# State sums through one 96-row product, mixing in plain F32, all convolution on VectorE, the first layer norm on ScalarE

### Which function is being tuned?

```python
def _forward(x, w_norm, W_in, w_conv, dt_bias, A_log, W_h2i, W_out):   # x is layer-normed
    xn = x * rsqrt(mean(x * x) + EPS) * w_norm
    proj = einsum('bld,td->blt', xn, W_in)          # z, xi, dt, Bm, Cm
    xi = silu(causal_depthwise_conv(xi, w_conv))    # 4 taps
    dt = softplus(dt + dt_bias)
    dA = exp(dt * -exp(A_log))
    u = (dt * xi.reshape(b, l, H, D_HEAD).mean(-1))[..., None] * Bm
    # for each token t: h = dA_t * h + u_t;  y_t = sum over the 16 states of h * C_t
    y = einsum('blh,ih->bli', y, W_h2i) * silu(z)
    return einsum('bli,di->bld', y, W_out) + x

x = x + layernorm(_forward(layernorm(x), ...))
x = x + layernorm(moe(layernorm(x), ...))           # router, shared and routed experts
```

### Which lines change?

The sum over states becomes a product of its own: two plain F32 products with a 0/1 matrix give y for 16 heads, three times over, in rows 0, 32 and 64 of a 96-row tile. ScalarE copies that tile as F32R (the high part), VectorE overwrites rows 32 to 47 with the low part, and one pass against a 96-row weight tile (high, high, low part of W_h2i) gives each chunk of the spread. The mixing takes the gated tile and W_out in plain F32, without splits. GpSimd keeps only the split of the projection weights and of 16 rows of W_h2i here: the convolution goes to VectorE, the first layer norm's output to ScalarE, and the larger part of the step size (ReLU of dt plus bias) goes from VectorE to ScalarE. On TensorE the last two projections come after the first state sum. The constants grow by 192 columns.

```diff
+YB = (0, 7)
...
+    head = np.arange(YK) % 32
+    for r in range(R):
+        c[:, C_SUM + YK * r:C_SUM + YK * (r + 1)] = (r * P + p[:, None]) // N == head[None, :]
...
+        wh_sb = sb("wh_sb", [P, DI])
+        wh3 = sb("wh3", [P, DI], F32R)
+        wo_sb = sb("wo_sb", [P, CI, D])
+        yk = sb("yk", [P, T], F32R)
...
-            for i in range(NT):
-                pool.wait_ge(nmr_ready, i // HI + 1)
-                g.tensor_scalar(xl_sb[:, i, :], x_sb[:, i, :], rstd[:, i:i + 1], nmr[:, i:i + 1], ALU.mult, ALU.add)\
-                    .then_inc(ln_ready, 1)
-
-            for n, (full, high, low, loaded) in enumerate(((wh_sb, wh_high, wh_low, wh_loaded),
-                                                           (wo_sb, wo_high, wo_low, wo_loaded))):
-                pool.wait_ge(loaded, 16)
-                g.tensor_copy(high[:], full[:]).then_inc(mixw_high_ready, 1)
-                pool.wait_ge(mixw_high_ready, n + 1)
-                g.tensor_tensor(out=low[:], in0=full[:], in1=high[:].bitcast(F32), op=ALU.subtract)\
-                    .then_inc(mixw_ready, 1)
-
-            steps = 0
-            pool.wait_ge(zeroed, 16 * SETS * (2 * T // P // 4 + 1))
-            for h, c in POOL_CONV:
-                pool.wait_ge(xi_ready, CI * h + c + 1)
-                s = slice(HT * h, HT * (h + 1))
-
...
-            def mixed_low(h, first, last):
-
-                s = slice(HT * h, HT * (h + 1))
-                for c in range(first, last):
-                    pool.wait_ge(cv_high_ready, CI * h + c + 1)
-                    nc.gpsimd.tensor_tensor(out=cv_low[:, c, s], in0=cv_sb[:, c, s],
-                                            in1=cv_high[:, c, s].bitcast(F32), op=ALU.subtract).then_inc(cv_low_ready, 1)
-
-            mixed_low(0, 0, CI)
-            mixed_low(1, 0, 2)
+            pool.wait_ge(wh_loaded, 16)
+            g.tensor_copy(wh3[0:YK, :], wh_sb[0:YK, :]).then_inc(wh_high_ready, 1)
+            pool.wait_ge(wh_high_ready, 1)
+            g.tensor_tensor(out=wh3[64:64 + H, :], in0=wh_sb[64:64 + H, :], in1=wh3[64:64 + H, :].bitcast(F32),
+                            op=ALU.subtract).then_inc(wh3_ready, 1)
...
 
-                    act.wait_ge(dt_read, R * h + r + 1)
-                    a.activation(sp_sb[:, r, s], bank[4 + (NPROJ * h + DT0 + r) % 4][:], ACT.Abs,
+                    n = NPROJ * h + DT0 + r
+                    act.wait_ge(proj_done, n + 1)
+                    a.activation(dt_sb[:, r, s], bank[4 + n % 4][:], ACT.Relu, bias=dt_bias[:, r:r + 1])
+                    a.activation(sp_sb[:, r, s], bank[4 + n % 4][:], ACT.Abs,
                                  bias=dt_bias[:, r:r + 1]).then_inc(abs_ready, 1)
...
-            def c_high_part(h, r):
+            def yk_high(h):
 
                 s = slice(HT * h, HT * (h + 1))
-                act.wait_ge(hc_ready, R * h + r + 1)
-                a.activation(xT_high[:, r, s], c_sb[:, r, s], ACT.Copy).then_inc(c_high_ready, 1)
-
-            def cv_high_part(h, first, last):
-
-                s = slice(HT * h, HT * (h + 1))
-                for c in range(first, last):
-                    act.wait_ge(gated_ready, CI * h + c + 1)
-                    a.activation(cv_high[:, c, s], cv_sb[:, c, s], ACT.Copy).then_inc(cv_high_ready, 1)
+                act.wait_ge(y_done, h + 1)
+                a.activation(yk[0:YK, s], bank[YB[h]][0:YK, :], ACT.Copy).then_inc(yk_high_ready, 1)
+
+            def layer_norm(first, last):
+
+                for i in range(first, last):
+                    act.wait_ge(nmr_ready, i // HI + 1)
+                    a.activation(xl_sb[:, i, :], x_sb[:, i, :], ACT.Identity, bias=nmr[:, i:i + 1],
+                                 scale=rstd[:, i:i + 1]).then_inc(ln_ready, 1)
 
             for h in range(2):
                 s = slice(HT * h, HT * (h + 1))
...
                 for r in range(R):
                     leave(h, C0 + r, c_sb[:, r, s], c_ready)
                 decay(h)
-                if h:
-                    c_high_part(0, 0)
-                    c_high_part(0, 1)
                 for r in range(R):
                     for c in (2 * r, 2 * r + 1):
-                        if (h, c) in POOL_CONV:
-                            act.wait_ge(conv_pool_ready, POOL_CONV.index((h, c)) + 1)
-                        else:
-                            act.wait_ge(conv_ready, sum((h, c) not in POOL_CONV for h, c in CHUNKS[:CI * h + c + 1]))
+                        act.wait_ge(conv_ready, CI * h + c + 1)
                         a.activation(cv_sb[:, c, s], cv_sb[:, c, s], ACT.Silu).then_inc(xs_ready, 1)
                     for c in (2 * r, 2 * r + 1):
                         leave(h, Z0 + c, sz_sb[:, c, s], z_ready, ACT.Silu)
-            cv_high_part(0, 0, 2)
-            c_high_part(1, 0)
-            cv_high_part(0, 2, CI)
-            c_high_part(1, 1)
+                    if h and r == 0:
+                        yk_high(0)
+            layer_norm(0, NT)
+            yk_high(1)
...
-                if h:
-                    step_size(0)
...
-            def c_low_part(h, r):
+            def yk_low(h):
 
                 s = slice(HT * h, HT * (h + 1))
-                dve.wait_ge(c_high_ready, R * h + r + 1)
-                v.tensor_tensor(xT_low[:, r, s], c_sb[:, r, s], xT_high[:, r, s].bitcast(F32), ALU.subtract)\
-                    .then_inc(c_low_ready, 1)
+                dve.wait_ge(yk_high_ready, h + 1)
+                v.tensor_tensor(yk[32:32 + H, s], bank[YB[h]][32:32 + H, :], yk[32:32 + H, s].bitcast(F32), ALU.subtract)\
+                    .then_inc(yk_ready, 1)
...
-            step_size(1)
             scan(0, 0)
             convolve(1, 0)
             finish_dt(1)
             scan(0, 1)
             convolve(1, 1)
-            c_low_part(0, 0)
-            c_low_part(0, 1)
             convolve(1, 2)
+            yk_low(0)
+            convolve(1, 3)
...
-                mixed_low(2)
-                mixed_low(3)
...
-            c_low_part(1, 0)
             scan(1, 1)
-            c_low_part(1, 1)
+            yk_low(1)
...
-            project(1, XI0, NPROJ)
+            project(1, XI0, NPROJ - 2)
...
-                pe.wait_ge(c_low_ready, R * (h + 1))
+                pe.wait_ge(yk_ready, h + 1)
                 for c in range(first, last):
                     b = H2I[h][c]
                     if h and b in H2I[0]:
                         pe.wait_ge(gated_ready, H2I[0].index(b) + 1)
                     elif b >= 4:
                         wait_left(2 * NPROJ - CI + b - 4)
-                    for r in range(R):
-                        cc, tt = slice(P * c, P * (c + 1)), slice(HT * h, HT * (h + 1))
-                        t.matmul(bank[b][:], wh_high[:, r, cc], xT_high[:, r, tt], start=(r == 0), stop=False)
-                        t.matmul(bank[b][:], wh_high[:, r, cc], xT_low[:, r, tt], start=False, stop=False)
-                        ins = t.matmul(bank[b][:], wh_low[:, r, cc], xT_high[:, r, tt],
-                                       start=False, stop=(r == R - 1))
-                    ins.then_inc(h2i_done, 1)
+                    t.matmul(bank[b][:], wh3[0:YK, P * c:P * (c + 1)], yk[0:YK, HT * h:HT * (h + 1)],
+                             start=True, stop=True).then_inc(h2i_done, 1)
+
+            def sum_states(h):
+
+                pe.wait_ge(hc_ready, R * (h + 1))
+                if h:
+                    wait_left(2 * NPROJ - CI + YB[h] - 4)
+                for r in range(R):
+                    ins = t.matmul(bank[YB[h]][0:YK, :], cst[:, C_SUM + YK * r:C_SUM + YK * (r + 1)],
+                                   c_sb[:, r, HT * h:HT * (h + 1)], start=(r == 0), stop=(r == R - 1))
+                ins.then_inc(y_done, 1)
 
             def mix(h):
 
                 for c in range(CI):
-                    if h and c >= 2:
-                        pe.wait_ge(cv_low_late, c - 1)
-                    else:
-                        pe.wait_ge(cv_low_ready, CI * h + c + 1)
+                    pe.wait_ge(gated_ready, CI * h + c + 1)
                     for i in range(HI * h, HI * (h + 1)):
                         if c == 0 and h:
                             pe.wait_ge(mix_read, i - HI + 1)
...
                         elif c == 0:
                             pe.wait_ge(gated_ready, H2I[0].index(i) + 1)
                         o, tt = bank[i % HI][:, 0:D], slice(P * i, P * (i + 1))
-                        t.matmul(o, cv_high[:, c, tt], wo_high[:, c, :], start=(c == 0), stop=False)
-                        t.matmul(o, cv_high[:, c, tt], wo_low[:, c, :], start=False, stop=False)
-                        ins = t.matmul(o, cv_low[:, c, tt], wo_high[:, c, :], start=False, stop=(c == CI - 1))
+                        ins = t.matmul(o, cv_sb[:, c, tt], wo_sb[:, c, :], start=(c == 0), stop=(c == CI - 1))
                         if c == CI - 1:
                             ins.then_inc(mix_done, 1)
 
-            pe.wait_ge(mixw_ready, 1)
```

(43 more changed lines are left out.)

### Where does the old version spend its time?

One profiled execution on the slowest core, in us unless ns is written; L12 is line 12 of the kernel. 1 busy time (PEld: TensorE's weight loads), 2 busy tenths in 40 slices (PEclk: granted clock), 3 DMA queues, 4 the chain that ended last, 5 costly groups with the idle time before them and its releaser, 6 DMA issues.

```text
span 266.9 us, 3621 instructions
## 1 busy us (share of the span) xinstructions
PE 210.4 (79%) x1190; PEld 144.3 (54%) x1190; DVE 162.9 (61%) x458; ACT 116.4 (44%) x267; POOL 131.6 (49%) x110
## 2 busy tenths in 40 slices
PE   8379979994969976797889899979997997983000
PEld 3257855882559864553367556554764663763000
DVE  4689999699798998669893123312121323525792
ACT  2257856965420754525420354523345444330042
POOL 2579800198251525000104757778887888347331
PEclk9859999999797999569999999995899999999555
DMA  6999200004910029700101569999997555499013
GB/s 197 381 382 418 85 1 0 1 0 158 416 56 0 2 64 395 249 0 0 39 5 39 132 158 330 302 298 216 252 267 220 101 94 94 50 308 318 3 39 118
DMA packets 23458, 41.30 MB, mean 155 GB/s; under 512 B 3728, under 2 KB 16784, under 8 KB 23440
## 3 DMA queue, kind: packets, MB, share of 16 engines
q1 hardware_dynamic: 18880, 33.07, 35.2%
q0 software_dynamic: 4560, 8.00, 15.2%
HBM read 31.49 MB, written 9.57 MB: 154 GB/s over the span
## 4 chain that ended last, share of the span: by engine, by line
DVE 30%; PE 22%; DMA 15%; POOL 11%; issue 11%; ACT 5%; SPq 3%; ACTq 0%; DVEq 0%; POOLq 0%
DMA sz_sb<-xf_rows,tok_u 6%; POOL sum_rows L486 6%; POOL sz_sb L477 5%; DMA sum_rows<-y_out,row_u 5%; DVE cv_sb L828 5%; PE bank L1211 3%; DMA acc_sb<-sum_rows 3%; DVE st L748 3%; SPq L390 2%; PE bank L1200 2%; PE bank L1159 1%; DMA w_full<-in_w_in 1%; PE bank L1147 1%; DVE sp_sb L848 1%; PE bank L1189 1%
## 5 line engine op out<-in xcount | busy, mean ns | idle before, releaser
L477 POOL DMA_INDIRECT sz_sb<-xf_rows,tok_u x32 | 31.8, 993 | 24.6 <-DVE tok_u L1049 15.2
L1085 DVE TENSOR_TENSOR sz_sb<-sz_sb,bank 128x128 f32<-128x128 f32 x32 | 9.2, 287 | 54.9 <-ACT sz_sb L724 54.9
L486 POOL DMA_INDIRECT sum_rows<-y_out,row_u x21 | 34.6, 1646 | 11.0 <-issue 4.6
L724 ACT ACTIVATE sz_sb<-bank 128x128 f32<-128x128 f32 x32 | 8.9, 277 | 39.8 <-PE bank L1320 39.8
L1147 PE MATMUL bank<-xT_high,w_high 128*128 128x512 f32 x56 | 23.3, 416 | 2.0 <-DVE xT_low L813 1.6
L1149 PE MATMUL bank<-xT_high,w_low 128*128 128x512 f32 x56 | 22.7, 405 | 0.0
L1148 PE MATMUL bank<-xT_low,w_high 128*128 128x512 f32 x56 | 22.6, 403 | 0.0
L828 DVE SCALAR_TENSOR_TENSOR cv_sb<-xi_sb,ch_sb,cv_sb 128x512 f32<-128x512 f32 x21 | 22.0, 1050 | 0.7
L1349 PEld LDWEIGHTS bank<-y_parts,hot 128*128 128x128 f32 x144 | 18.7, 200 | 3.8 <-issue 3.1
L1349 PE MATMUL bank<-y_parts,hot 128*128 128x256 f32 x144 | 20.6, 298 | 0.0
L1310 PE MATMUL bank<-cst,sz_sb 128*128 128x128 f32 x64 | 14.1, 304 | 7.2 <-DMA sz_sb<-xf_rows,tok_u 6.9
(11 more groups left out here) (174 smaller groups left out, 518.7 us busy)
## 6 DMA issues: line engine op xcount, KB each, us to landing
ring<-in_w_exp SPq DMA_DIRECT2D x18, 512.0 KB, 5.5
ring_late<-in_w_exp SPq DMA_DIRECT2D x14, 512.0 KB, 5.9
sum_rows<-zeros SPq DMA_DIRECT2D x8, 512.0 KB, 9.7
acc_sb<-sum_rows SPq DMA_DIRECT2D x16, 256.0 KB, 5.7
w_full<-in_w_in SPq DMA_DIRECT2D x7, 256.0 KB, 5.1
x_sb<-in_x SPq DMA_DIRECT2D x4, 256.0 KB, 3.7
xf_rows<-xn_sb SPq DMA_DIRECT2D x2, 512.0 KB, 6.8
out_x<-x_sb SPq DMA_DIRECT2D x4, 256.0 KB, 2.1
```

The source lines that it names most:

```text
L477: pool.indirect_dma_start(out=xg[:, j % RING, :], out_offset=None, in_=xf_dram, in_offset=bass.IndirectOffsetOnAxis(ap=tok_u[:, j:j + 1], ...
L486: pool.indirect_dma_start(out=sum_dram[n % SETS], out_offset=bass.IndirectOffsetOnAxis(ap=row_u[:, j:j + 1], axis=0), in_=y_out[:, n % YS, ...
```

### How long did it take before?

| stretch, us | what runs | PE busy | DVE busy | ACT busy | POOL busy | granted clock |
|---|---|---|---|---|---|---|
| 24.0 to 40.0 | projections, first half | 14.37 | 15.71 | 11.06 | 8.36 | 1.00 |
| 40.0 to 54.0 | projections, second half | 14.00 | 11.18 | 10.78 | 1.42 | 1.00 |
| 54.0 to 66.4 | their end, scan, convolutions | 8.56 | 12.19 | 7.69 | 11.50 | 1.00 |
| 66.4 to 77.0 | spread, gates | 10.50 | 8.65 | 3.64 | 2.97 | 0.84 |
| 77.0 to 85.2 | mixing of the first half, last scan | 6.16 | 6.94 | 2.09 | 2.91 | 0.79 |
| 85.2 to 97.3 | spread and mixing of the second half | 11.97 | 11.75 | 6.21 | 5.14 | 1.00 |

### Faster or slower?

Run time went down by 1.5%.

The changed kernel takes 264.8 us (median of 20 runs, 262.39 to 267.28) against 269.94 us before (median of 20); the ratio is 0.985, with a 95% interval of 0.9822 to 0.9878. The profiled execution's span went from 266.9 to 262.9 us.

The account below looks back on a forecast made before the run. Up to about 98 us the kernel was taken as a relay between VectorE and TensorE, with GpSimd and ScalarE in the links. Savings of 2 + 1.9 + 1 = 5 us off 269.5 gave 264.5 us, 8 times in 10 between 260.5 and 268.5.

Parts of the forecast that it names:

- a sum of 5 us: Whole kernel: 2 us (second spread's input), 1.9 us (late splits) and 1 us (less disturbance) off 269.5 us.
- VectorE ends its last scan 6 to 8 us earlier: VectorE, end of the last scan: some 6 to 8 us earlier than at 82.7 us.
- The projections end perhaps 2 us earlier: TensorE's projections: nearly gapless, so they can't follow all of VectorE's gain and end perhaps 2 us earlier.
- F32 mixing 7.6 us a half, the state sum 2 us, the spread 1 us: TensorE, per half: mixing 7.6 us instead of 5.7, new state sums 2 us, spread 1 us instead of 5.6.
- About 2 us lost to the low clock after the fourth bank's wait: TensorE's mixing: still stops at its fourth bank, now longer, and restarts at the low clock, losing about 2 us.
- The second spread's input is ready near 82 us instead of 84: Start condition of the second half's spread: its input is ready near 82 instead of 84 us.
- From there VectorE is ahead by its two subtractions (1.86 us) and 1 us of less disturbance: After the second spread's input: VectorE sets the pace, saving two late splits (1.86 us) and about 1 us of disturbance.
- the account of F32 mixing itself: Mixing: plain F32 costs TensorE 1.9 us more a half; dropping two late splits saves VectorE 1.86 us.
- the disturbance by GpSimd in two places only: VectorE: first convolution's three steps 7.02 us, 2.33 without GpSimd's weight work; about 1 us after the second spread's input.
- The way to a slower kernel that I named: Low-clock F32 mixing filling both halves, twice 7.6 us above plan: about 272 us; slower by over 2% got 0.06.

### Why the prediction held in its time and where its account fell short

The forecast was 264.5 us from a sum of 5 us; measured were 264.8 us, 5.1 us less, and 4.6 us less at the first read of a mixed tile of the second half (93.21 against 97.82 us), called the checkpoint here. The forecast of the time held; the cause that it gave for the larger part of the gain did not.

**The main cause of the measured gain is that the split of the gated tiles and of W_out is gone, and in it above all the work that GpSimd did for the split beside VectorE.** Put into the old kernel alone, plain F32 mixing gave 265.01 us, ratio 0.9825 (0.9719 to 0.9931), and the same checkpoint, 93.20 us. With F32 mixing but that work of GpSimd and ScalarE left running, its results used by nothing and waited for by no product, the kernel took 269.64 us, ratio 0.9988 (0.993 to 1.0047); on the same chip F32 mixing with only VectorE's two subtractions left in took 265.55 us, ratio 0.9861 (0.9824 to 0.9898). The splits were dear through what they held up, not through the three passes. Nor did TensorE wait long for them: in the kernel before, its mixing of the second half stands still for at most 0.4 us between passes.

GpSimd's share is seen in VectorE's durations while GpSimd runs: the last two scans 2.20 and 2.00 us against 1.28, short operations 1.0 to 1.1 us against 0.17, and the three steps of the first convolution 7.02 us in the kernel before, 4.34 with F32 mixing alone and 2.33 after the whole change. With the work left in, the checkpoint came 6.3 us later than with F32 mixing alone (99.46 against 93.20 us). Of that, 3.5 us were VectorE's delay up to the restart of mixing, 1.7 us the low clock after the longer gap (1.90 instead of 0.92 us) and 1.1 us VectorE's wait for GpSimd's last sums. ScalarE's copies were left in together with GpSimd's work and were not timed apart. In that trace they delayed nothing in the first 5.2 us: ahead of each copy of h*C that the second spread needs, ScalarE stood idle for 4.2 us or more. In the last 1.1 us they can have a share.

The Trainium skill, "SBUF — State Buffer", section "Who interferes with whom", says that a VectorE instruction with two SBUF inputs contends with a GpSimd instruction that reads SBUF. The trace agrees: the scans and convolution steps read two tiles from SBUF and were stretched, while a gate, with one input in PSUM, took its usual 0.68 us beside GpSimd's sum of 128x512 elements. Of VectorE's two-port modes the same section says that whoever issues first gets the shared pair of ports for the whole instruction, and that the other one is fully blocked. The trace of the kernel before has a wait that looks like it: GpSimd subtracted from 88.40 to 89.70 us, and an operation of VectorE on 128x2 elements that started at 88.63 us ended at 89.72, after 1.09 us instead of 0.17. In which mode it ran, no run here shows.

- *VectorE ends its last scan 6 to 8 us earlier.* Right: 74.8 instead of 82.7 us, 7.9 us.
- *The projections end perhaps 2 us earlier.* Too much. They ended at 63.5 us instead of 62.6, with the first state sum now ahead of the last two. That sum held them for some 1.75 us (the pass ahead of it starts at 58.55 us and the second one behind it at 60.77, where two steps otherwise take 0.47), which leaves 0.8 us.
- *F32 mixing 7.6 us a half, the state sum 2 us, the spread 1 us.* Nearly right: 7.07 us for 16 products at the full clock, 1.88 and 1.20 us.
- *About 2 us lost to the low clock after the fourth bank's wait.* Right in kind, a little large. The granted clock was 0.79 from 72.06 to 79.26 us, and 13 products took 7.36 us after 3.25 us of idle time. With the gap filled by idle products they took 5.88, so 1.5 us; about 0.5 us of them came through to the checkpoint. It was no new loss: in the kernel before, the 39 passes behind the same bank held the queue for 6.2 us where the 0.118 us of a pass at the full clock make 4.6.
- *The second spread's input is ready near 82 us instead of 84.* Right: 82.5 us. Of VectorE's 7.9 us only 1.5 are left here. The rest goes in the 7.02 us for which VectorE waits, because the second half's state sum stands behind the first half's mixing in TensorE's queue.
- *From there VectorE is ahead by its two subtractions (1.86 us) and 1 us of less disturbance.* Right as a size: that stretch fell from 13.8 to 10.7 us, 3.1 us. The 1 us is partly luck. Two operations on 128x2 elements alone gave back 1.8 us (1.09 and 1.08 us before, 0.17 and 0.16 after), and a wait of 1.02 us for GpSimd's residual sum, which the forecast did not have, took most of the difference.

**The step that failed is the account of F32 mixing itself.** The prediction priced it as 1.9 us more TensorE time a half and credited it only behind the second spread, with the two late subtractions and part of 1 us of less disturbance. The gain ahead of that it took from the rest of the change. The runs show another thing: F32 mixing alone brings the restart of mixing from 79.04 to 76.07 us, the second spread from 85.28 to 81.60 and the checkpoint from 97.82 to 93.20. The 96-row product, the convolution on VectorE, the layer norm and step size on ScalarE then bring the last scan 4 us further forward (78.8 to 74.8 us) and the checkpoint not at all (93.21 us). What they give is used up by the new chain of state sum, copy and low part behind the mixing, and by the low clock after the longer gap: VectorE begins its reads of the first half's mixed tiles at 82.51 us, where with F32 mixing alone it begins them at 80.76. The two equal checkpoints are reached on different paths. With F32 mixing alone VectorE waits 1.41 us for TensorE there; after the whole change TensorE's shorter spread has brought its products forward, and VectorE comes to the read without a wait. I also priced the disturbance by GpSimd in two places only (the first convolution, and 1 us at the end) and left out the two scans, 1.6 us together.

The rest is not worthless by itself. With split mixing it gave 266.86 us, ratio 0.9907 (0.9821 to 0.9993): by the median over half of the gain, by the interval anything from almost nothing to all of it. By the medians the two parts don't add; that both free the same stretch of VectorE is the likely reason, argued and not measured. In the change as it stands, GpSimd's early work put back (the first layer norm's output, and a split of W_out that nothing uses) cost 2 to 3 us at the checkpoint by its trace. That kernel took 268.58 us, and the 1.8 us by which its trace was further behind at the end lie in the experts' stage and stay open.

VectorE's own two subtractions count for little where TensorE sets the point: left in the old kernel with F32 mixing they moved the checkpoint by about 0.5 us (265.55 us in all). In the changed kernel, where VectorE comes to that read without a wait, this was not tried.

The way to a slower kernel that I named, the low clock over both halves of the mixing, came in part: the second half's 16 products took 8.64 us where the full clock gives 7.07. VectorE was busy with its statistics meanwhile and had no idle time ahead of its read of the first of these tiles, so the loss was hidden there.

### What carries over to other kernels?

When a precision split is dropped, price what made the split, not only the passes: here 18 us of GpSimd and ScalarE work (4.2 for W_out, 8.5 of subtractions, 5.0 of copies) went with it, GpSimd's part held up VectorE, and that outweighed slower products. A test that keeps the suspected work running but lets nothing wait for it separates "in the way" from "waited for" in one run. And when an engine is freed, follow its result to the next in-order queue: 7.9 us won on VectorE were 1.5 us behind TensorE's mixing.

### What did the runs show of the hardware that was not expected?

- A tiny VectorE operation can wait for a whole GpSimd one: 128x2 elements took 1.08 us instead of 0.17 while GpSimd subtracted 128x512 elements (1.29 us), with F32 mixing and the splitting work left in.
- The same 13 F32 products of 256 columns took 5.88 us after 0.92 us of idle time and 7.57 us after 1.90 us, in two kernels that differ in GpSimd's and ScalarE's work alone; after 3.25 us it was 7.36 us.
- A plain F32 product of 512 columns cost about 0.9 us (two with 96 output rows: 1.88 us by their row, 1.75 us by what they held up the passes behind them) where one F32R pass costs 0.23 us, so three split passes (0.69 us) are cheaper on TensorE. It still paid to drop them.
